# Edge convolution on one core: gathers without fills, paced by the steps, and a bank of its own for the turned maxima

### Which function is being tuned?

```python
xn = (x - mean) * rsqrt(var + 1e-5) * gamma + beta
xi, xj = xn[dst], xn[src]
h = relu(concatenate([xi, xj - xi], axis=-1) @ W1 + b1)      # 128 wide
msg = h @ W2 + b2                                            # 64 wide
agg = relu(segment_max(msg, dst, num_segments=6250))         # 0 where no edge
out = layernorm(x + agg)
```

### Which lines change?

The fill behind each gather, and the wait for it, go away; the three small tiles that were cut out of the filled one become tiles of their own. Some early gathers wait for points of the preparation (`tables_at`). A gather into a slot of the table's rows waits, pair by pair, for four points of the step that used the slot before: its rows transposed, its hidden layer taken, the running maximum of the step before it, and its share of the node one-hots. From step 16 on the turned maxima go to `ps_x`, which the early steps alone used; there TensorE no longer waits for them ahead of `messages`, and `sums_of` comes behind `select`.

```diff
+    OWN = 16
+    def own_bank(j):
+        return OWN <= j < LAST - 2
+    def freed(i):
+        return gathered[NX + i - NXB]
-        spacer = sb("spacer", [P, 3 * C])
+        xblk = sb("xblk", [P, C])
+        cen_sq = sb("cen_sq", [P, C])
+        yblk = sb("yblk", [P, C])
-        xblk, cen_sq, yblk = spacer[:, 0:C], spacer[:, C:2 * C], spacer[:, 2 * C:3 * C]
-        spaced = sem("spaced")
+        def ps_turn(j):
+            return ps_x if own_bank(j) else ps_mr
# GpSimd
-            handshakes = [0]
-            def space():
-                pool.memset(spacer[:, :], 0.0).then_inc(spaced, 1)
-                handshakes[0] += 1
-                pool.wait_ge(spaced, handshakes[0])
+            tables_at = {(3, 2): (weights_ready, 1), (4, 0): (a_lo, 1), (4, 2): (a_lo, 4), (5, 0): (a_lo, 6), (5, 2): (a_lo, 8),
+                         (6, 0): (a_lo, 10), (6, 2): (a_lo, AU), (7, 0): (b_odd, 2), (7, 2): (b_odd, AU - AG),
+                         (8, 0): (flag_ready, 1), (8, 2): (last_r_ready, 1), (9, 0): (last_r_ready, 2)}
             def gather(g):
                 k = gathered[g]
                 b, q = divmod(k * TG, SB)
                 for t in range(TG):
+                    if (g, t) in tables_at:
+                        pool.wait_ge(*tables_at[g, t])
                     for h in range(sides(k)):
                         pool.indirect_dma_start(xs[:, g, t, h, :], None, x[:, :],
                                                 bass.IndirectOffsetOnAxis(ap=src_ix[:, b, q + t, h:h + 1], axis=0))\
                             .then_inc(rows_in[g], 16)
-                        space()
             def gather_wide(i):
...
                 for t in range(TG):
+                    if i >= NXB and t == 1:
+                        pool.wait_ge(hid_sb, freed(i) + 1)
+                    if i >= NXB and t == 2:
+                        pool.wait_ge(run_ready, freed(i))
+                    if i >= NXB and t == 3:
+                        pool.wait_ge(oh_ready, ahead[freed(i)])
                     for h in range(2):
                         pool.indirect_dma_start(xb[:, u, t, h, :], None, b_dram[:, :],
                                                 bass.IndirectOffsetOnAxis(ap=src_ix[:, b, q + t, h:h + 1], axis=0))\
                             .then_inc(wide_in[u], 16)
-                        space()
# ScalarE, take_rows(j), and TensorE, turn(j): ps_mr becomes ps_turn(j)
# TensorE, the loop over steps
-                    if 1 <= k < LAST:
+                    if 1 <= k < LAST and own_bank(k - 2):
+                        messages(k - 1)
+                    elif 1 <= k < LAST:
                         older(k)
                     if k + 1 in picked:
                         pe.wait_ge(x_sb, taken.index(k + 1) + 1)
                     select(n, n + fill[k])
                     n += fill[k]
+                    if own_bank(k - 2):
+                        pe.wait_ge(rows_sb, k - 1)
+                        sums_of(k - 2)
```

More of the change, by code:

```diff
@@ L691, in take_rows @@
                     act.wait_ge(turn_ps, j + 1)
-                    act.activation(rows[:, j % 2, :, 0:C], ps_mr[:, :].rearrange("p (t c) -> p t c", c=C),
+                    act.activation(rows[:, j % 2, :, 0:C], ps_turn(j)[:, :].rearrange("p (t c) -> p t c", c=C),
                                    ACT.Copy).then_inc(rows_sb, 1)
@@ L1204, in turn @@
                     for t in range(TG):
-                        last = pe.transpose(ps_mr[:, t * P:(t + 1) * P], runmax[:, j % 2, t * P:(t + 1) * P], ident[:, :])
+                        last = pe.transpose(ps_turn(j)[:, t * P:(t + 1) * P], runmax[:, j % 2, t * P:(t + 1) * P], ident[:, :])
                     last.then_inc(turn_ps, 1)
```

### What does the profiler show before the change?

One profiled execution on the slowest core, in us unless ns is written; L12 is line 12 of the kernel. 1 busy time (PEld: TensorE's weight loads), 2 busy tenths in 40 slices (PEclk: granted clock), 3 DMA queues, 4 the chain that ended last, 5 costly groups with the idle time before them and its releaser, 6 DMA issues.

```text
span 2064.8 us, 33134 instructions
## 1 busy us (share of the span) xinstructions
PE 1697.3 (82%) x12117; PEld 918.1 (44%) x12305; DVE 1297.4 (63%) x2070; ACT 873.0 (42%) x968; POOL 1662.8 (81%) x2696
## 2 busy tenths in 40 slices
PE   4599998888888888888888888887887887988884
PEld 3344554444444444444444444444444444444442
DVE  5477876656666557556666565665675665766642
ACT  4455544433444344334444343444343443444341
POOL 7878778888888888888888888888888888888886
PEclk7699999998999999989999999999999999999995
DMA  6733433333333343334333423433333333333231
GB/s 172 221 78 104 104 108 101 93 94 88 104 92 97 89 105 89 97 86 108 89 93 91 105 77 93 110 98 89 95 102 96 87 97 89 104 83 103 78 83 29
DMA packets 132844, 202.41 MB, mean 98 GB/s; under 512 B 74828, under 2 KB 76937, under 8 KB 132648
## 3 DMA queue, kind: packets, MB, share of 16 engines
q0 software_dynamic: 43440, 85.03, 19.7%
q1 hardware_dynamic: 87946, 115.04, 17.6%
q10 hardware_dynamic: 1294, 0.20, 0.1%
HBM read 189.19 MB, written 12.60 MB: 98 GB/s over the span
## 4 chain that ended last, share of the span: by engine, by line
POOL 79%; issue 18%; PE 2%; DMA 0%; DVE 0%; POOLq 0%; ACT 0%; DVEq 0%
POOL xb L519 57%; POOL spacer L492 18%; POOL xb L501 4%; PE ps_g L1155 1%; DMA xb<-b_dram,src_ix 0%; PE ps_g L1162 0%; PE ps_h L1214 0%; PE ps_mr L1199 0%; PE ps_mr L1205 0%; PE ps_h L1224 0%; PE ps_acc L1243 0%; POOLq L513 0%; PE ps_h L1231 0%; POOL out L535 0%; DVE late L772 0%
## 5 line engine op out<-in xcount | busy, mean ns | idle before, releaser
L519 POOL DMA_INDIRECT xb<-b_dram,src_ix x1248 | 1192.1, 955 | 361.0 <-POOL spacer L492 336.5
L928 DVE TENSOR_SCALAR oh<-ps_k 128x1024 bf16<-128x1024 bf16 x1372 | 849.6, 678 | 1.0
L1155 PE MATMUL ps_g<-oh,xtab 128*128 128x512 bf16 x2556 | 587.8, 380 | 27.6 <-issue 26.0
L1002 DVE TENSOR_TENSOR_SCAN runmax<-rb,runmax,ps_mr 128x512 f32<-128x512 bf16 x196 | 250.2, 1276 | 363.9 <-PE ps_mr L1199 362.8
L697 ACT ACTIVATE hid<-ps_h,bias 128x1024 f32<-128x1024 f32 x196 | 218.5, 1115 | 476.8 <-PE ps_h L1224 423.8
L1155 PEld LDWEIGHTS ps_g<-oh,xtab 128*128 128x128 bf16 x2744 | 253.5, 98 | 348.8 <-issue 68.2
L1214 PE MATMUL ps_h<-ident,xb 128*128 128x128 f32 x1248 | 195.7, 309 | 258.9 <-DMA xb<-b_dram,src_ix 258.8
L492 POOL MEMSET spacer<- 128x192 f32 x1340 | 365.7, 273 | 1.5
L692 ACT ACTIVATE best<-ps_mr 128x512 f32<-128x512 f32 x196 | 116.9, 596 | 565.5 <-PE ps_mr L1205 565.5
L1162 PE MATMUL ps_g<-oh,xtab 128*64 128x512 bf16 x2744 | 331.7, 381 | 0.8 <-DVE oh L928 0.8
L981 DVE TENSOR_TENSOR best<-ps_acc,last_key 128x336 f32<-128x336 f32 x196 | 99.2, 506 | 304.6 <-PE ps_mr L1205 304.5
(11 more groups left out here) (182 smaller groups left out, 584.4 us busy)
## 6 DMA issues: line engine op xcount, KB each, us to landing
kb<-keys_dram SPq DMA_DIRECT2D x98, 504.0 KB
rb<-reset_dram SPq DMA_DIRECT2D x98, 256.0 KB
xb<-b_dram,src_ix POOLq DMA_INDIRECT x1248
src_t<-in_src SPq DMA_DIRECT2D x56, 256.0 KB
aw<-a_dram SPq DMA_DIRECT2D x196, 31.5 KB
a_dram<-oh SPq DMA_DIRECT2D x6, 672.0 KB, 3.6
xwin<-xp_dram SPq DMA_DIRECT2D x196, 10.5 KB
out<-y SPq DMA_DIRECT2D x182, 10.5 KB
```

What stands on the lines that cost most here:

```text
L519: pool.indirect_dma_start(xb[:, u, t, h, :], None, b_dram[:, :], bass.IndirectOffsetOnAxis(ap=src_ix[:, b, q + t, h:h + 1], axis=0))\
L928: dve.tensor_scalar(oh[0:PN, n % NOH, :], node_keys_ps, n % TN + 0.5, None, ALU.is_equal).then_inc(oh_ready, 1)
L1002: dve.tensor_tensor_scan(runmax[:, (k - 1) % 2, :], rb[:, s, i * GE:(i + 1) * GE], ps_mr[:, :], runmax[:, k % 2, GE - 1:GE], ALU.add, ALU. ...
L1155: last = pe.matmul(ps_g[:, h, :], xtab[0:PN, t, 0:2, :].rearrange("p w c -> p (w c)"), oh[0:PN, n % NOH, h * GE:(h + 1) * GE], start=t == ...
```

### How long did it take before?

| what | value |
|---|---|
| time, median of 3 runs | 2063.02 us (2062.9 to 2064.1) |
| the profiled execution's own time | 2066.83 us |
| its span in the profile | 2064.8 us |
| PE busy | 1697.3 us (82%) |
| POOL busy | 1662.8 us (81%) |
| DVE busy | 1297.4 us (63%) |
| ACT busy | 873.0 us (42%) |
| chain of waits, by engine | POOL 79%, issue 18%, PE 2% |
| mean granted TensorE clock | 0.911 of full |

### Did it help?

New time over old: 0.850, so faster.

The changed kernel takes 1752.27 us (median of 8 runs, 1749.9 to 1757.23) against 2061.86 us before: 0.850 of it, with a 95% interval of 0.8489 to 0.8511. The profiled execution took 1754.71 us, its span is 1752.8 us.

A forecast was written before the change was run, and what follows sets the result against it. GpSimd's gather queue sets the pace (1.52 us a gather, 10.1 us a step); without fills TensorE sets the end at 8.4 us a step, so 177 x 1.7 us, some 300 us, off 2063 us: 1765 us, range 1722 to 1880 us.

The forecast's parts named there:

- What of a gather stays: GpSimd's gather queue without fill and handshake: between 0.955 and 1.24 us a gather, so 6.4 to 8.3 us a step.
- way to a slower end: Gathers without fills hold each other or the vector engine up: 1.6 us each, run about 2165 us; chance of slower 0.08.
- The paced waits: New GpSimd waits look at the step whose slot is refilled, about nine steps early; they only pace GpSimd while TensorE is behind.
- TensorE's step: TensorE then sets the end: 8.4 us a step taken, against 10.1 us before; 8.0 us without idle.
- an early stretch: TensorE on slots filled ahead: 1653 matmuls in 240 us against 2385 in 400 us, about 8.7 us a step, 8% idle.
- 177 x 1.7 us: Steps between 160 and 1950 us times the saving per step: some 300 us off 2063 us.
- Preparation and end: The parts outside the stretch from 160 to 1950 us, left as they are.
- The step that failed: Turning the maxima into their own bank and moving the sums takes away a wait that costs almost nothing now.

### Why was the prediction right, and what it did not see?

The prediction was 1765 us, with a range of 1722 to 1880 us; measured were 1752.3 us against 2061.9 us. It was right about what set the pace and what would set it next; that its time came out so close is in part luck.

**The main cause.** The time fell because the fills, with the waits for them, left GpSimd's queue of gathers, which set the pace. Taking the fills alone out of the old kernel gave 1712.9 us; putting the fills alone back into the changed one gave 2063.8 us, the old time. The prediction read this from GpSimd's groups: a gather every 1.52 us, all of a step's 10.1 us, while TensorE stood 246.5 us for want of rows.

**What of a gather stays.** The prediction put it between 0.955 us and, if the whole idle gap stayed, 1.24 us. It is 1.254 us, just over the upper end: the 0.30 us ahead of a gather come without a fill as well. With the fill in place but not waited for, a gather came every 1.39 us and the kernel took 1901.9 us in its one run. The prediction's way to a slower end was that gathers without fills hold each other or VectorE up, at 1.6 us a gather, a figure that no row stood behind. They did not: a gather took 0.949 us against 0.955 us before, and VectorE's scan 1.275 us against 1.276 us.

**The paced waits.** The new waits ahead of the gathers, on points of the step that used the slot before, were said only to pace GpSimd while TensorE is behind it. The runs agree: the changed kernel with the sums back in their old place, paced waits in, took 1712.0 us, and the old kernel without fills and without paced waits 1712.9 us. In the changed kernel GpSimd is not held up at all: no wait ahead of a table gather is longer than 0.3 us, which every gather shows. With half of the gathers left out it waited hundreds of microseconds at those points, and the time was the same 1751.5 us.

**TensorE's step.** The prediction set the step at 8.4 us, between 8.0 us (TensorE never idle) and 8.7 us (an early stretch in which slots were still filled ahead), without saying why, and got 300 us by 177 x 1.7 us. The same 177 steps took 1490 us instead of 1790 us, 8.42 us each instead of 10.11 us. The number fits for a reason that the prediction did not have: its 8.4 us is 0.2 us too long for the old order of TensorE's work, and the new order, which it priced at nothing, costs about as much. With the fills out alone a step takes 8.22 us. The wait for rows, 1.39 us a step, is gone (246.5 us over 177 steps), and about 0.5 us more (10.11 - 1.39 - 8.22) because TensorE, which no longer stops, runs at a granted clock of 1.00 instead of 0.93; the groups behind the wait became shorter (a transpose 273 ns instead of 307 ns), while the matmuls of the picking stayed at 379 ns. The Trainium skill, page "TensorE: Matmul & The Clock Gate", section "Part 1: The HAM clock gate", says that the clock is low by default and that activity releases it; the trace agrees, with a mean of 0.93 where TensorE kept stopping for rows and 1.00, that is 2.4 GHz, where it did not stop. The change then adds 0.23 us a step back, 8.45 us between 300 and 1600 us. Without that, the changed kernel takes 1712.0 us, below 1722 us, the lower end of the range: that the time fell inside it is luck. Preparation and end stayed as they were, as the prediction assumed: VectorE's first scan starts 90.1 us into the profiled run before and 91.8 us after, and the last one 15.1 us ahead of the end in both.

**The step that failed.** The prediction said of two parts of the change together, the bank of its own for the turned maxima and the move of the sums (the matmuls that pick each destination's last edge) behind the picking, that they take away a wait that costs almost nothing. The wait was indeed small, 0.2 us over 160 to 1950 us ahead of the messages of the kernel before:

```profile
L1199 PE MATMUL ps_mr<-hid,w 128*64 128x512 f32 x710 | 217.3, 694 | 0.2 <-ACT best L692 0.2
```

For the bank nothing else shows. For the sums the prediction left out that a moved group of matmuls has new neighbours. Putting the sums back ahead of the picking took the changed kernel from 1752.3 to 1712.0 us; moving the sums alone, in the old kernel without fills, took that from 1712.9 to 1756.8 us. So the move costs some 40 us, 0.23 us in each of about 175 steps. It shows as no wait. A step with the same work took 8.12 us instead of 7.85 us: the sums 0.58 us instead of 0.45 us, the turning of the maxima behind them 0.50 us instead of 0.44 us, and 0.08 us at the end of the picking. It falls only on the steps in which the half of the picking with 128-column weights comes last; where the half with 64-column weights does, in some 15% of the steps, the same work took 8.02 us with the sums ahead and 8.01 us with them behind (nine node tiles, messages to the group behind the turning; 7.74 and 8.03 us in the other steps). In the weight-load rows (PEld) the loads of the sums and of the turning begin together with their matmuls in the new place, where in the old one they began 0.43 and 0.21 us ahead. That these late loads are why the seams are longer is read from the rows; no run took the order and the loads apart, so it stays argued.

**What sets the end next.** TensorE sets the pace of the changed kernel: with half of the gathers left out it took the same 1751.5 us. But GpSimd is only just fast enough: 6.72 gathers a step (1190 in 177 steps) at 1.254 us are 8.43 us, no less than TensorE's 8.42 us. Gathers issued and transposes done (one for one) up to 400 and up to 1600 us tell how far ahead GpSimd is; they were 220 and 168 at 400 us in the changed kernel and in the one with the fills out alone. At 1600 us, gathers (POOL) and transposes (PE), first the changed kernel, then the other:

```profile
L533 POOL DMA_INDIRECT xb<-b_dram,src_ix x1177 | 1117.7, 950 | 358.7 <-issue 337.7 <-DVE oh L941 16.8 <-DVE runmax L1015 1.5
...
L1227 PE MATMUL ps_h<-ident,xb 128*128 128x128 f32 x1128 | 146.2, 273 | 0.0
```

```profile
L518 POOL DMA_INDIRECT xb<-b_dram,src_ix x1178 | 1116.4, 948 | 359.0 <-issue 357.5 <-PE ps_h L1212 1.5
...
L1212 PE MATMUL ps_h<-ident,xb 128*128 128x128 f32 x1168 | 151.4, 273 | 0.0
```

The lead falls from 52 to 49 gathers in the changed kernel, and from 52 to 10 in the other, whose TensorE steps are shorter: there the slots filled ahead last just to the end, and TensorE waited 0.3 us for rows. The last gather starts at 1687.5 us in the changed kernel and at 1687.6 us in the other, and behind it the other still took 22 us to its end, so with these gathers little below 1710 us is to be had from a faster TensorE; that is an estimate and was not tried.

### What carries over to other kernels?

Where one engine's queue sets the pace, count what each of its instructions costs from start to start, idle gap included, and multiply by the count: 1.517 us before and 1.254 us after, 0.264 us less in each of 1340 gathers, is 353 us, the most that the shorter queue could give. Taking the fills alone out brought 352 us, because TensorE, at a granted clock of 1.00 instead of 0.93, could just follow. Once an engine is saturated, the order of its instructions is a cost of its own: a reordering that takes away no real wait can lose time at the seams between groups, and here it showed when steps with equal work were compared start to start, and in the rows of the weight loads, not in the waits. Test the parts of a change one by one, also when the whole is faster: here leaving one part out made it 2.3% faster still.

### What did the runs show of the hardware?

- An indirect gather of 128 rows held GpSimd for 0.95 us, and back to back one came every 1.25 us: 0.30 us idle stood ahead of each. Behind an unrelated fill of 0.27 us this idle time was 0.16 us, or 0.27 us where the fill was waited for.
- Gathers without a pause between them did not slow each other (0.949 us against 0.955 us each), nor TensorE: with half of them left out the time was the same.
- Sixteen small matmuls (128x42 weights, 65 columns) took 0.45 us of TensorE's time behind fp32 messages, with bf16 matmuls on 64-column weights behind them, and 0.58 us behind bf16 matmuls on 128-column weights, with the same operands and no wait.
- Of four orders of the same sums and picking that ran, one was 0.28 us shorter (7.74 us against 8.01 to 8.03 us with nine node tiles): sums, 64-column weights, 128-column weights, fp32 transposes.
